# The first feed-forward of a two-layer perceiver: from three phases over all tiles to one pipeline tile by tile

## The chip, the cores and the metric

One core of one Trainium2 chip runs the whole kernel. The metric is device time in microseconds (us) of one execution. Tokens are 1024 (32 sequences of 32), the model width is 512, and a tile is 128 tokens, so there are 8 tiles.

## The reference, cut to what matters

Six sublayers follow each other; each normalises its input (no scale or shift) and adds its result to the stream. The change touches the third, the feed-forward of the first layer. In it x is the normalised input, and both products take quantised rows and ternary weights:

```python
def activation_quant(x):
    scale = 127.0 / jnp.clip(jnp.max(jnp.abs(x), axis=-1, keepdims=True), EPS, None)
    return jnp.clip(jnp.round(x * scale), -128.0, 127.0) / scale
...
def bitlinear(x, w, b):
    return jnp.einsum('bsd,fd->bsf', activation_quant(x), weight_quant(w)) + b

x + bitlinear(layernorm(gelu(bitlinear(x, w1, b1)), gamma, beta), w2, b2)
```

The hidden width is 2048. The ternary weights are made in earlier sublayers and lie in a DRAM tensor named ternary.

## The kernel before

All sublayers are blocks with one hand-written program for each engine; semaphores order them, and every block ends with all engines. The stream X stays on chip. The third sublayer is `feed_forward("f0", ...)` with biased set; the sixth is the same function without the biased parts. Its work is staged over all eight tiles.

**Up phase.** DVE (`ln_vector`) makes the roots of the input norm for all tiles, then for each tile the normed rows (L201), their largest value (L232), short steps (L234 to L239) and the rescaled rows (L241). PE turns them (`ln_tensor`, L256), ACT copies them out as integers (L267), and PE multiplies with w1 (L1782, 16 passes of 512 columns a tile). ACT takes each half out of PSUM (L1828), POOL adds b1 (L1883), and ACT runs Gelu over the tile (L1839). DVE adds b2 to X (L1934) in between. PE's order interleaves the turn of a tile with the up product of the tile before.

**Norm of the hidden rows.** For four tiles at a time (`hidden_roots`), DVE takes statistics (L1910, L1913) and short steps (L1916 to L1928), with a square root on ACT between (L1834). ACT norms a tile (L1858), POOL multiplies by gamma (L1886) and adds a quarter of beta (L1889), DVE adds the rest (L1942).

**Down phase.** For each tile DVE quantises the hidden row (L232 to L241). PE turns it in 16 pieces over four PSUM banks (L1795), ACT copies each bank out (L1873), PE multiplies with w2 (L1805, 16 passes of 512 columns), and DVE adds the result to X (L1899) and takes the statistics for the next sublayer (L170).

The loads go through SP's queue (L1757 to L1762) at the block's start. The next block begins with POOL clearing BIG (L1211) and DVE making the next roots (L182 to L195).

Of the kernel before, what the change touches and what calls it, by code (L numbers as in the profile page):

```python
# [7 lines left out]
ALU = mybir.AluOpType  # L8
ACT = mybir.ActivationFunctionType
AX_X = mybir.AxisListType.X  # L10
F32 = mybir.dt.float32
F32R = mybir.dt.float32r
BF16 = mybir.dt.bfloat16

P = 128
B, S, D = 32, 32, 512
TOK = B * S
NT = TOK // P
BPT = P // S
DC = D // P  # L20
# [6 lines left out]
F, FC = 2048, 2048 // 128  # L27
# [5 lines left out]
FP = NW // P // PIECE  # L33
EPS = 1e-5
MAGIC = 12582912.0
# [41 lines left out]
def build(nc, dram, out):  # L77
    ctx = ExitStack()
    with ctx:
        def sb(name, shape, dt=F32, stack=ctx, side="left"):  # L80

            return stack.enter_context(nc.sbuf_tensor(name, shape, dt, side=side))
# [6 lines left out]
        def sem(name):  # L89
            layer_sems.append(nc.alloc_semaphore(name))  # L90
            return layer_sems[-1]

        X = sb("X", [P, NT, D])
        BIG = sb("BIG", [P, 16 * TOK])
        HN = sb("HN", [P, 2, D])
        ident = sb("ident", [P, P])
        ones = sb("ones", [P, P])
        negm = sb("negm", [P, 1])
        masks = sb("masks", [P, 3, S])
        stats = sb("stats", [P, NT, 6])  # L100
        meanvar = sb("meanvar", [P, NT, 2])
        veps = sb("veps", [P, NT])
        sd = sb("sd", [P, NT])
        rr = sb("rr", [P, NT])
        rt = sb("rt", [P, NT])
        rstd = sb("rstd", [P, NT])
        xmax = sb("xmax", [P, NT])
        xinv = sb("xinv", [P, NT])
        xscale = sb("xscale", [P, NT])
        xdeq = sb("xdeq", [P, NT])  # L110
        wmean = sb("wmean", [P, FW])
# [44 lines left out]
        ln_count = [0]  # L156
# [10 lines left out]
        def tile_stats(dve, t, added):  # L167

            dve.wait_ge(added, t + 1)
            dve.bn_stats(stats[:, t, :], X[:, t, :]).then_inc(ln_stat, 1)  # L170
# [72 lines left out]
        def ln_scalar_root(act, use):  # L243
            act.wait_ge(ln_var, use + 1)
            act.activation(sd[:, :], veps[:, :], ACT.Sqrt).then_inc(ln_std, 1)  # L245
# [1453 lines left out]

        def feed_forward(name, use, first, biased, func, store):

            stack = ExitStack()
# [253 lines left out]
        sublayers = [  # L1958
            l0_cross,
            lambda: narrow_attention("sa", 1, float(1.0 / np.sqrt(np.float32(D // H))), 1, True, False),  # L1960
            lambda: feed_forward("f0", 2, 0, True, ACT.Gelu, False),
            lambda: narrow_attention("xa", 3, float(1.0 / np.sqrt(np.float32(D // H))), 2, False, True),
            lambda: wide_attention(4),
            lambda: feed_forward("f1", 5, 2, False, ACT.Gelu_apprx_tanh, True),
# [63 lines left out]
```

## Time and profile before

| | |
|---|---|
| median of 3 runs | 1461.63 us (1454.99 to 1462.31) |
| profiled execution | 1460.48 us |
| its span, first to last instruction | 1458.7 us |
| mean granted TensorE clock | 0.896 of full |
| busy share of the span | PE 86%, DVE 67%, ACT 47%, POOL 31% |

The shares are means over six sublayers with different limits; what the change touches lies between 720 and 903 us of the span. A granted clock of 0.50 is 1.2 GHz and 1.00 is 2.4 GHz. Busy times count the instructions of an engine; idle time in brackets behind a line of the timeline is that ahead of it, with what ended it.

### The profile page before, as it was taken

The numbers are of one execution on the slowest core, as the hardware profiler recorded it, in microseconds if no ns is written. First come the engines' busy times: TensorE is split into PE (matmuls) and PEld (weight loads), VectorE is DVE, ScalarE is ACT, GpSimd is POOL, SyncE is SP. The second block draws the span as 40 slices with busy tenths as digits, with TensorE's granted clock in tenths as the row PEclk, the third lists the DMA queues.
The fourth block names the chain that finished last, engine by engine and source line by source line (L and its number), as shares of the span: only waits on it lengthen the run. The fifth ranks groups of instructions, "written<-read, shape, count | busy, mean of one in ns | idle before, by whom it ended". The sixth has DMA issues, their size and how long they took to land. (4 is left out here: it accounts for less than half of the span.)

```text
span 1458.7 us, 17164 instructions
## 1 busy us (share of the span) xinstructions
PE 1247.9 (86%) x6258; PEld 938.0 (64%) x6274; DVE 976.6 (67%) x1567; ACT 687.6 (47%) x1198; POOL 451.9 (31%) x348
## 2 busy tenths in 40 slices
PE   5999998799999958999571265899699999899799
PEld 4666654588867846898430143578578887578555
DVE  6777786599974753358669996447676535567566
ACT  3565564688873517122165331632255513555273
POOL 1565555677830030040054762100035520000000
PEclk9999999899999988968886577877889997999899
DMA  4333431324323620010230001000111110046301
GB/s 165 126 119 118 131 103 40 82 70 123 83 71 118 245 94 0 1 37 1 72 137 0 0 1 58 1 30 1 37 47 48 44 31 14 0 173 245 116 1 58
DMA packets 64051, 103.69 MB, mean 71 GB/s; under 512 B 22400, under 2 KB 43232, under 8 KB 58848
## 3 DMA queue, kind: packets, MB, share of 16 engines
q1 hardware_dynamic: 63968, 102.59, 21.3%
q8 instruction: 51, 0.84, 0.2%
q14 instruction: 32, 0.26, 0.1%
HBM read 92.07 MB, written 10.50 MB: 70 GB/s over the span
## 5 line engine op out<-in xcount | busy, mean ns | idle before, releaser
L583 POOL TENSOR_TENSOR roped<-roped,turned 128x512 f32<-128x512 f32 x96 | 125.8, 1326 | 98.5 <-DVE turned L549 98.5
L1795 PE MATMUL PS<-ident,BIG 128*128 128x128 f32 x256 | 39.5, 321 | 72.9 <-DVE BIG L241 71.7
L256 PE MATMUL PS<-ident,HN 128*128 128x128 f32 x192 | 40.3, 355 | 69.8 <-DVE HN L201 49.6
L1795 PEld LDWEIGHTS PS<-ident,BIG 128*128 128x128 f32 x256 | 35.7, 167 | 78.2 <-issue 56.0
L256 PEld LDWEIGHTS PS<-ident,HN 128*128 128x128 f32 x192 | 29.9, 183 | 85.7 <-DVE HN L201 44.2
L549 DVE TENSOR_TENSOR roped<-PS,rope_q_sb 128x512 f32<-128x512 f32 x96 | 65.6, 683 | 16.6 <-ACT turned L489 12.6
L1211 POOL MEMSET BIG<- 128x4096 f32 x8 | 28.4, 3590 | 142.7 <-POOLq L860 110.1
L1873 ACT ACTIVATE f_hq<-PS,negm 128x512 bf16<-128x512 f32 x64 | 40.3, 690 | 67.8 <-PE PS L1795 67.7
L1782 PE MATMUL PS<-f_w,f_xq 128*128 128x512 bf16 x248 | 61.0, 400 | 10.2 <-ACT f_xq L267 9.4
L819 DVE TENSOR_REDUCE nmax<-PS 128x1 f32<-128x257 f32 x128 | 54.4, 425 | 20.9 <-PE PS L719 20.0
L1883 POOL TENSOR_TENSOR BIG<-BIG,f_b 128x2048 f32<-128x2048 f32 x8 | 37.6, 4735 | 99.0 <-DMA f_beta<-in_beta 98.4
L719 PE MATMUL PS<-kT,BIG 128*128 128x257 f32 x256 | 62.7, 389 | 2.5 <-ACT kT L783 2.5
L138 PE MATMUL PS<-wa_HT,wa_wqk 128*128 128x512 f32 x160 | 63.2, 395 | 1.6 <-DVE wa_HT_low L222 1.6
L768 ACT ACTIVATE PS<-PS,nmax 128x257 f32<-128x257 f32 x128 | 57.2, 447 | 12.8 <-DVE nmax L819 12.8
L139 PE MATMUL PS<-wa_HT_low,wa_wqk 128*128 128x512 f32 x160 | 62.8, 393 | 0.0
L140 PE MATMUL PS<-wa_HT,wa_wqk_low 128*128 128x512 f32 x160 | 62.8, 392 | 0.0
L1805 PE MATMUL PS<-f_w,f_hq 128*128 128x512 bf16 x248 | 59.2, 394 | 0.4
L1587 POOL TENSOR_TENSOR BIG<-BIG,wa_turned 128x512 f32<-128x512 f32 x32 | 46.7, 1458 | 39.6 <-DVE wa_turned L1609 39.6
L719 PEld LDWEIGHTS PS<-kT,BIG 128*128 128x128 f32 x256 | 49.3, 194 | 11.1 <-ACT kT L783 2.7
L952 PE MATMUL PS<-wa_out_w,wa_out_part 128*128 128x512 f32 x128 | 51.0, 398 | 5.8 <-DVE wa_out_part_low L989 5.4
L201 DVE TENSOR_SCALAR HN<-X,meanvar,rstd 128x512 f32<-128x512 f32 x48 | 38.0, 801 | 23.7 <-PE PS L256 23.5
L138 PE MATMUL PS<-HT,wq 128*128 128x512 f32 x128 | 52.2, 408 | 1.6 <-DVE HT_low L222 1.6
(279 smaller groups left out, 3746.6 us busy)
## 6 DMA issues: line engine op xcount, KB each, us to landing
raw<-in_ffw SPq DMA_DIRECT2D x16, 1024.0 KB, 4.9
xo_raw<-in_ffw SPq DMA_DIRECT2D x8, 1024.0 KB, 5.7
f_w<-ternary SPq DMA_DIRECT2D x4, 2048.0 KB, 10.6
wa_out_raw<-in_ffw SPq DMA_DIRECT2D x8, 1024.0 KB, 5.6
wa_raw<-in_wqk SPq DMA_DIRECT2D x20, 256.0 KB, 2.6
wq_raw<-in_wq SPq DMA_DIRECT2D x16, 256.0 KB, 2.6
kv<-in_ctx SPq DMA_DIRECT2D x32, 128.0 KB, 2.7
kt<-in_ctx SPq DMA_DIRECT2D x64, 64.0 KB, 2.6
```

What stands on the lines that cost most here:

```text
L138: pe.matmul(psum, w, x, start=(n == 0), stop=False)
L139: pe.matmul(psum, w, x_low, start=False, stop=False)
L140: ins = pe.matmul(psum, w_low, x, start=False, stop=(n == last))
L256: last = pe.transpose(PS[:, banks[t % 2], c * P:(c + 1) * P], HN[:, t % 2, c * P:(c + 1) * P], ident[:, :])
L549: return dve.tensor_tensor(by_batch(dst), by_batch(src), table(k, m), ALU.mult)
L583: added = pool.tensor_tensor(roped[:, h % 2, m, cols], roped[:, h % 2, m, cols], turned[:, m, cols], ALU.add)
L719: pe.matmul(PS[:, g, 0:L], by_batch[:, b, g * P:(g + 1) * P], kT[:, b % 2, 0:L], start=True, stop=True).then_inc(score_done, 1)
L768: act.activation(PS[:, g, 0:L], PS[:, g, 0:L], ACT.Exp, bias=nmax[:, b % 2, g:g + 1], accum_out=rsum[:, b % 2, g:g + 1]).then_inc(exp_done, 1)
L819: dve.tensor_reduce(nmax[:, b % 2, g:g + 1], PS[:, g, 0:L], AX_X, ALU.max, negate=True).then_inc(max_done, 1)
L1782: last = pe.matmul(up_banks(n)[:, f * 512:(f + 1) * 512], xq[:, d, t * P:(t + 1) * P], w1[:, d, at:at + 512], start=(d == 0), stop=(d == D ...
L1795: last = pe.transpose(PS[:, f, c * P:(c + 1) * P], hid[:, t, k * P:(k + 1) * P], ident[:, :])
L1805: last = pe.matmul(PS[:, DOWN_BANKS[t % 2], :], hq[:, t % 2, k, :], w2[:, k, :], start=(k == 0), stop=(k == FC - 1))
```

## The change

The third sublayer gets a function of its own. Prologue: ACT makes all normed rows; DVE makes their scales in three groups of tiles (0 and 1, 2 to 5, 6 and 7) and rescales the rows; PE turns the rows of a group and then a matrix of inverse scales of that group, which becomes a row operand (`qrow`). b1 is loaded as three single rows, split in a high and a low part, and enters the up product as a fifth pass for each 512 columns (`qrow` times `brow`), divided by the row scale that Gelu then multiplies by.

Loop: PE's order is the up product of tile t+1, the turn of tile t-1, the down product of tile t-1. ACT's is Gelu out of PSUM with its row sums, a Square with its row sums, the quantising pass of the tile before, and the four copies of the tile before. DVE centres a tile and multiplies by gamma in one pass, takes the variance from the Square's sums, gets the inverse root from a power on POOL with one refining step, adds beta scaled by the deviation in one pass, takes the largest value, and makes the scales. The residual of a tile two behind is added between the variance and the refining step. b2 is added to X by POOL. The turns use two PSUM banks where four were used, the down product one where two were, and the hidden rows lie in a ring of three tiles.

```diff
+def ln_roots(dve, use):
...
+    return c
+def feed_forward_normed(name, use, first):
...
+        BR = 96
+        brow = sb(name + "_brow", [BR, F], F32R, stack=stack)
+        braw = sb(name + "_braw", [BR, F], stack=stack)
+        qcols = sb(name + "_qcols", [P, NT, P], stack=stack)
+        qrow = sb(name + "_qrow", [P, NT, P], F32R, stack=stack)
+        qhigh = sb(name + "_qhigh", [P, NT], F32R, stack=stack)
...
+        ring = BIG[:, 0:3 * F].rearrange("p (n f) -> p n f", n=3)
+        rows = W[:, :, :].rearrange("p a f -> p (a f)").rearrange("p (t d) -> p t d", t=NT)
...
+        LN_BANKS, DOWN_BANK = (4, 6), 7
+        TURN_BANKS = (5, 6)
+        ROW_BANK = 5
+        GROUPS = (range(0, 2), range(2, 6), range(6, NT))
+        FH = F // 2
+        def up_bank(j):
+            return PS[:, 2 * j:2 * j + 2, :].rearrange("p b n -> p (b n)")
...
+        @block.sync
+        def _(sp):
+            sp.wait_ge(cleared, 1)
+            for r in range(0, BR, 32):
+                sp.dma_start(braw[r:r + 1, :], dram["b1"][0:1, :]).then_inc(brow_in, 16)
+            for w, w_in, i in ((w1, w1_in, first), (w2, w2_in, first + 1)):
...
+                if i == first:
+                    sp.dma_start(gamma[:, :], dram["gamma"]).then_inc(b_in, 16)
+                    sp.dma_start(beta[:, :], dram["beta"]).then_inc(b_in, 16)
+                    sp.dma_start(b2[:, :], dram["b2"]).then_inc(b2_in, 16)
+        @block.gpsimd
+        def _(pool):
+            pool.memset(braw[:, :], 0.0).then_inc(cleared, 1)
+            pool.memset(qcols[:, :, :].rearrange("p t k -> p (t k)"), 0.0).then_inc(cleared, 1)
+            pool.wait_ge(b2_in, 16)
+            pool.wait_ge(xn_done, NT)
+            for t in range(3):
+                pool.tensor_tensor(X[:, t, :], X[:, t, :], b2[:, :], ALU.add).then_inc(bias_done, 1)
+            for t in range(NT):
+                pool.wait_ge(var_done, t + 1)
+                pool.tensor_tensor(hr0[:, t:t + 1], hve[:, t:t + 1], mhalf[:, :], ALU.pow
+                                   ).then_inc(pow_done, 1)
+                if t + 3 < NT:
+                    pool.tensor_tensor(X[:, t + 3, :], X[:, t + 3, :], b2[:, :], ALU.add
+                                       ).then_inc(bias_done, 1)
+        @block.tensor
+        def _(pe):
+            def turn_input(t):
...
+            def turn_rows(g):
+                pe.wait_ge(qcols_done, g + 1)
+                if g:
+                    pe.wait_ge(qrow_done, g)
+                for n, t in enumerate(GROUPS[g]):
+                    last = pe.transpose(PS[:, ROW_BANK, n * P:(n + 1) * P], qcols[:, t, :], ident[:, :])
+                last.then_inc(qrow_turned, 1)
+            def up(t):
+                pe.wait_ge(ln_ht, use * NT + t + 1)
+                pe.wait_ge(qrow_done, 1 + (t >= 2) + (t >= 6))
+                if t == 0:
+                    pe.wait_ge(w1_in, 16)
+                    pe.wait_ge(brow_done, 1)
+                for j in range(2):
+                    if t:
+                        pe.wait_ge(gelu_done, 2 * (t - 1) + j + 1)
+                    for f in range(2):
+                        at = j * FH + f * 512
+                        out_ = up_bank(j)[:, f * 512:(f + 1) * 512]
+                        pe.matmul(out_, qrow[0:BR, t, :], brow[:, at:at + 512], start=True, stop=False)
+                        for d in range(DC):
+                            last = pe.matmul(out_, xq[:, d, t * P:(t + 1) * P], w1[:, d, at:at + 512],
+                                             start=False, stop=(d == DC - 1))
+                    last.then_inc(up_done, 1)
+            def turn(t):
+                pe.wait_ge(hq_in, t + 1)
+                for f in range(4):
+                    n = 4 * t + f
+                    if n >= 2:
+                        pe.wait_ge(ht_copied, n - 1)
+                    for c in range(4):
+                        k = 4 * f + c
...
+                    last.then_inc(ht_done, 1)
+            def down(t):
+                if t:
+                    pe.wait_ge(added, t)
+                else:
+                    pe.wait_ge(w2_in, 16)
...
+            for t in GROUPS[0]:
+                turn_input(t)
+            turn_rows(0)
+            for g in (1, 2):
+                for t in GROUPS[g]:
+                    turn_input(t)
+                turn_rows(g)
+            up(0)
+            for t in range(NT + 1):
+                if t + 1 < NT:
+                    up(t + 1)
+                if t:
+                    turn(t - 1)
+                    down(t - 1)
+        @block.scalar
+        def _(act):
+            def norm(t):
+                act.activation(rows[:, t, :], X[:, t, :], ACT.Identity, scale=rstd[:, t:t + 1],
+                               bias=nbias[:, t:t + 1]).then_inc(xn_done, 1)
+            def copy_input(t):
+                act.wait_ge(ln_turn, use * NT + t + 1)
...
+            def copy_rows(g):
...
+            def gelu(t):
+                for j in range(2):
+                    act.wait_ge(up_done, 2 * t + j + 1)
+                    act.activation(ring[:, t % 3, j * FH:(j + 1) * FH], up_bank(j), ACT.Gelu,
+                                   scale=xdeq[:, t:t + 1], accum_out=hsum[:, t, j:j + 1]
+                                   ).then_inc(gelu_done, 1)
+            def square(t):
+                act.wait_ge(mu_done, t + 1)
+                act.activation(junk[:, :], ring[:, t % 3, :], ACT.Square, bias=negmu[:, t:t + 1],
+                               accum_out=hsq[:, t:t + 1]).then_inc(square_done, 1)
+            def quantise(t):
+                act.wait_ge(scale_done, t + 1)
+                act.activation(ring[:, t % 3, :], W[:, t % 2, :], ACT.Identity, scale=hscale[:, t:t + 1],
+                               bias=posm[:, 0:1]).then_inc(hq_in, 1)
+            def copy_hidden(t):
+                for f in range(4):
+                    act.wait_ge(ht_done, 4 * t + f + 1)
+                    if t >= 2 and f == 0:
+                        act.wait_ge(down_done, t - 1)
...
+            ln_scalar_root(act, use)
+            act.wait_ge(nbias_done, 1)
+            norm(0)
+            norm(1)
+            act.wait_ge(brow_in, 48)
+            act.activation(brow[:, :], braw[:, :], ACT.Copy).then_inc(brow_high, 1)
+            norm(2)
+            norm(3)
+            copy_input(0)
+            copy_input(1)
+            copy_rows(0)
+            for t in range(4, NT):
+                norm(t)
+            for g in (1, 2):
+                for t in GROUPS[g]:
+                    copy_input(t)
+                copy_rows(g)
+            for t in range(NT + 1):
+                if t < NT:
+                    gelu(t)
+                    square(t)
+                if t:
+                    quantise(t - 1)
+                    copy_hidden(t - 1)
+        @block.vector
+        def _(dve):
+            c = ln_roots(dve, use)
...
+            c2 = Chain(dve, step_done)
+            def rows_low():
+                dve.wait_ge(brow_high, 1)
+                dve.tensor_tensor(brow[32:33, :], braw[32:33, :], brow[32:33, :], ALU.subtract
+                                  ).then_inc(brow_done, 1)
+            def scales(g):
+                ts = GROUPS[g]
+                cols = slice(ts[0], ts[-1] + 1)
+                for t in ts:
+                    dve.wait_ge(xn_done, t + 1)
+                    c2.step(dve.tensor_reduce(xmax[:, t:t + 1], rows[:, t, :], AX_X, ALU.max,
+                                              apply_absolute_value=True))
+                c2.join()
...
+                for t in ts:
+                    dve.tensor_scalar(rows[:, t, :], rows[:, t, :], xscale[:, t:t + 1], MAGIC,
+                                      ALU.mult, ALU.add).then_inc(ln_norm, 1)
+                if g == 0:
+                    dve.wait_ge(cleared, 2)
...
+            def centre(t):
+                cols = slice(t, t + 1)
+                dve.wait_ge(gelu_done, 2 * t + 2)
+                dve.tensor_scalar(negmu[:, cols], hsum[:, t, 0:1], hsum[:, t, 1:2], -1.0 / F,
+                                  ALU.add, ALU.mult).then_inc(mu_done, 1)
+                dve.wait_ge(mu_done, t + 1)
+                if t == 0:
+                    dve.wait_ge(b_in, 32)
+                if t < 2:
+                    dve.wait_ge(ln_turn, use * NT + (t + 1) * NT // 2)
+                else:
+                    dve.wait_ge(hq_in, t - 1)
+                c2.step(dve.scalar_tensor_tensor(W[:, t % 2, :], ring[:, t % 3, :], negmu[:, cols], gamma[:, :],
+                                                 ALU.add, ALU.mult))
+            def residual(t):
+                dve.wait_ge(down_done, t + 1)
+                dve.wait_ge(bias_done, t + 1)
+                dve.scalar_tensor_tensor(X[:, t, :], PS[:, DOWN_BANK, :], deq2[:, t:t + 1],
+                                         X[:, t, :], ALU.mult, ALU.add).then_inc(added, 1)
+                if t:
+                    tile_stats(dve, t - 1, added)
+            def shift(t):
+                cols = slice(t, t + 1)
+                dve.wait_ge(square_done, t + 1)
+                dve.tensor_scalar(hve[:, cols], hsq[:, cols], 1.0 / F, EPS, ALU.mult, ALU.add
+                                  ).then_inc(var_done, 1)
+                if t >= 2:
+                    residual(t - 2)
+                dve.wait_ge(pow_done, t + 1)
...
+                c2.step(dve.scalar_tensor_tensor(W[:, t % 2, :], beta[:, :], hsig[:, cols], W[:, t % 2, :],
+                                                 ALU.mult, ALU.add))
+                c2.join()
+                c2.step(dve.tensor_reduce(hmax[:, cols], W[:, t % 2, :], AX_X, ALU.max,
+                                          apply_absolute_value=True))
+                c2.join()
...
+                                  ALU.mult, ALU.mult).then_inc(scale_done, 1)
+            scales(0)
+            rows_low()
+            scales(1)
+            scales(2)
+            for t in range(NT):
+                centre(t)
+                shift(t)
+            residual(NT - 2)
+            residual(NT - 1)
+            tile_stats(dve, NT - 1, added)
...
         sublayers = [
             l0_cross,
             lambda: narrow_attention("sa", 1, float(1.0 / np.sqrt(np.float32(D // H))), 1, True, False),
-            lambda: feed_forward("f0", 2, 0, True, ACT.Gelu, False),
+            lambda: feed_forward_normed("f0", 2, 0),
             lambda: narrow_attention("xa", 3, float(1.0 / np.sqrt(np.float32(D // H))), 2, False, True),
             lambda: wide_attention(4),
             lambda: feed_forward("f1", 5, 2, False, ACT.Gelu_apprx_tanh, True),
```

Left out are allocations, the bodies that equal those of the kernel before, and the short steps between the passes. `ln_roots` is the first part of `ln_vector`, up to the roots.

## Rows read from the trace of the kernel before

**Rows 1.** Timeline at the stage's ends: start, length, engine, line, operation

```profile
720.95 0.93 SPq L1757 DMA_DIRECT2D f_w<-ternary  x2
...
729.79 4.14 PE L1782 MATMUL PS<-f_w,f_xq 128*128 128x512 bf16 x15 [0.22 <-issue]
...
899.53 1.27 DVE L170 BATCH_NORM_STATS2 stats<-X 128x6 f32<-128x512 f32 x2
...
902.36 10.46 POOL L1211 MEMSET BIG<- 128x4096 f32 x3 [32.56 <-POOLq L1971]
...
903.08 2.82 DVE L184 TENSOR_SCALAR veps<-meanvar 128x8 f32<-128x8 f32 x1
```

**Rows 2.** Windows: stretch, length, busy PE, PEld, DVE, ACT, POOL, clock, DMA, GB/s

```profile
720.90:744.70 23.80, 14.53 (x66) 7.88 (x68) 17.56 (x63) 9.18 (x10) 1.33 (x1) 0.78 0.82 320
744.70:784.50 39.80, 21.31 (x90) 9.59 (x92) 30.91 (x17) 29.60 (x25) 36.30 (x8) 0.76 0.00 0
784.50:828.50 44.00, 0.00 (x0) 0.00 (x0) 42.80 (x63) 12.83 (x9) 24.43 (x8) 0.50 0.00 0
828.50:902.40 73.90, 53.84 (x252) 35.23 (x256) 60.16 (x65) 28.94 (x36) 29.18 (x9) 0.78 0.00 1
```

**Rows 3.** DMA issues: count, KB each, median us to landing

```profile
f_w<-ternary SPq DMA_DIRECT2D x4, 2048.0 KB, 10.6
```

**Rows 4.** Groups by line, 720.9 to 902.3, ACT: busy us, mean ns, idle before

```profile
L1873 ACT ACTIVATE f_hq<-PS,negm 128x512 bf16<-128x512 f32 x32 | 21.0, 687 | 50.7 <-PE PS L1795 50.6
...
L1828 ACT ACTIVATE BIG<-PS,xdeq 128x1024 f32<-128x1024 f32 x16 | 17.2, 1111 | 4.0 <-PE PS L1782 4.0
L1858 ACT ACTIVATE BIG<-BIG,f_hroot 128x2048 f32<-128x2048 f32 x8 | 16.5, 2084 | 0.0
```

**Rows 5.** The same view, DVE

```profile
L232 DVE TENSOR_REDUCE xmax<-BIG 128x1 f32<-128x2048 f32 x8 | 18.3, 2286 | 0.3
...
L1899 DVE SCALAR_TENSOR_TENSOR X<-PS,f_deq,X 128x512 f32<-128x512 f32 x8 | 6.0, 748 | 10.9 <-PE PS L1805 10.9
...
L232 DVE TENSOR_REDUCE xmax<-HN 128x1 f32<-128x512 f32 x8 | 5.5, 686 | 0.3
...
L201 DVE TENSOR_SCALAR HN<-X,meanvar,rstd 128x512 f32<-128x512 f32 x8 | 4.4, 544 | 12.8 <-PE PS L256 12.8
...
L234 DVE TENSOR_SCALAR xmax<-xmax 128x1 f32<-128x1 f32 x16 | 2.5, 153 | 0.6
```

**Rows 6.** Timeline: POOL and DVE side by side, then a DVE pass alone

```profile
805.07 1.26 POOL L1889 TENSOR_TENSOR BIG<-BIG,f_beta 128x512 f32<-128x512 f32 x1
...
812.08 4.50 POOL L1886 TENSOR_TENSOR BIG<-BIG,f_gamma 128x2048 f32<-128x2048 f32 x1
812.18 4.42 DVE L1922 TENSOR_TENSOR f_hroot<-f_hroot 128x4 f32<-128x4 f32 x1
...
882.21 1.74 DVE L1942 TENSOR_TENSOR BIG<-BIG,f_beta 128x1536 f32<-128x1536 f32 x1
```

**Rows 7.** Timeline of PE: first feed-forward's down phase, then second's

```profile
859.38 0.15 PEld L1805 LDWEIGHTS PS<-f_w,f_hq 128*128 128x128 bf16 x1 [0.28 <-issue]
...
873.07 3.68 PE L1795 MATMUL PS<-ident,BIG 128*128 128x128 f32 x16 [4.29 <-DVE BIG L241]
...
1427.49 3.62 PE L1805 MATMUL PS<-f_w,f_hq 128*128 128x512 bf16 x16
...
1430.94 1.91 PE L1795 MATMUL PS<-ident,BIG 128*128 128x128 f32 x16
```

**Rows 8.** One line's instructions in the first sublayer: min/median/max ns

```profile
L494 ACT ACTIVATION_READ_ACCUMULATOR raw<-raw x16: 181/191/193, 36.0 to 244.8; 128x1 f32 x16
```

**Rows 9.** Window in the second feed-forward's down phase, columns as in rows 2

```profile
1415.00:1453.00 38.00, 37.79 (x229) 23.67 (x232) 25.56 (x37) 18.33 (x31) 0.00 (x0) 1.00 0.11 42
```

**Rows 10.** Timeline of ACT: a table load and what follows

```profile
795.18 1.28 ACT L1839 ACT_TABLE_LOAD   x1
796.48 1.91 ACT L1839 ACTIVATE BIG<-BIG 128x2048 f32<-128x2048 f32 x1
```

More of the change, by code:

```diff
@@ L1696, in wide_attention @@
                             wo, o_in, lambda h: dram["wo1"][:, h, :], 2)
+        def ln_roots(dve, use):
+            c = Chain(dve, ln_dve, ln_count[0])
+            dve.wait_ge(ln_stat, NT * (use + 1))
+            for t in range(NT):
+                c.step(dve.bn_aggr(meanvar[:, t, :], stats[:, t, :]))
+            c.join()
+            dve.tensor_scalar(veps[:, :], meanvar[:, :, 1], EPS, None, ALU.add).then_inc(ln_var, 1)
+            dve.wait_ge(ln_std, use + 1)
+            c.step(dve.reciprocal(rr[:, :], sd[:, :]))
+            c.join()
+            c.step(dve.tensor_tensor(rt[:, :], rr[:, :], rr[:, :], ALU.mult))
+            c.join()
+            c.step(dve.tensor_tensor(rt[:, :], rt[:, :], veps[:, :], ALU.mult))
+            c.join()
+            c.step(dve.tensor_scalar(rt[:, :], rt[:, :], -0.5, 1.5, ALU.mult, ALU.add))
+            c.join()
+            c.step(dve.tensor_tensor(rstd[:, :], rr[:, :], rt[:, :], ALU.mult))
+            c.join()
+            return c
```

115 lines of the change are left out of this document (added).

## The prediction

> **What bounds the kernel now.** I read the granted clock and span first, then the timeline of the first feed-forward, then its busy time by stretch, then its instruction groups, and last the PE and DVE lines that show the two clock levels and the port that DVE and POOL share.
>
> The stage runs from the first weight load at 720.95 to the next stage's first POOL memset at 902.36, 181.4 us [rows 1]; its last statistic ends at 900.80. The windows [rows 2] show what it spends: in 744.7 to 784.5 POOL is busy 36.3 of 39.8 us; in 784.5 to 828.5 PE does nothing for 44 us, while DVE is busy 42.8 with statistics and small steps; in the last 74 us DVE is busy 60 and PE 54. So the stage is three phases behind each other, each with another engine as its bound, and PE is empty through the middle one. The reader is to see that the loss is not slow instructions but phases that do not overlap.
>
> **What is removed.** POOL's 8 adds of b1 and 8 multiplications by gamma (one took 4.50 us [rows 6]) and its beta quarters, DVE's share of beta, its 32 hidden statistics, both roots. gamma now goes with the subtraction of the mean, beta in one DVE pass, the mean comes out of the Gelu's accumulator and the variance out of a Square. What this is worth follows from the new length of the stage, which I build in four parts: prologue, fill, eight-tile period, tail.
>
> **Prologue.** Before, PE began the first up product at 729.79, 8.8 us in. Now up(0) stands behind all eight input turns and three turns of row scales.
> - POOL first clears 2048 and 1024 columns; by 3.49 us for 4096 [rows 1] that is 2.6 us, and SP's loads wait for the first 1.7 of it. DVE's small tensor_scalar steps can be held meanwhile: in the next stage one took 2.82 us beside such a memset. Between 0 and 2.6; I take 1. The negative mean times the root, which ACT needs for its norms, is then ready at about 724.8.
> - ACT stops between norms 1 and 2 for the three one-row loads of b1, which SP issues after that memset; behind this wait stand norms 2 and 3, and so DVE's group 1. I put their landing at 727, before DVE is done with group 0 at 729.9, so it costs nothing; 5 us later it would cost about 3.
> - The weights' load took 10.6 us [rows 3]; issued some 3.5 us later, w1 lands near 736, ahead of its use. gamma, beta, b2 and w2 follow and are wanted later still; pow stands behind POOL's b2 adds, which end about 12 us before the first pow.
> - DVE: group 0 is two reductions of 0.69, six small steps at 0.19 (0.153 and the gap), two rescales of 0.54, four short copies at 0.18: 4.3 us after a first norm on ACT (about 0.8; a quarter of the 2.08 pass [rows 4] with its fixed part). rows_low is one partition but 2048 columns, 2.2 us by the 1.74 for 1536 [rows 6]. Groups 1 and 2 are 6.8 and 4.3. Sum 17.6 us, after 725.6: 743.2 [rows 5]. Three POOL adds of b2 (1.26 each [rows 6]) may hold DVE's rescales: 0 to 3.8, I take 0.8.
> - PE's last turn of rows ends at about 744.5. So up(0) starts 14.7 us later than before: what the prologue costs.
>
> **Fill.** PE comes cold: between 4.3 us (20 passes at 0.216, from 3.45 between the start of 16 and that of what follows) and 8.6 (at 0.43, the gap between two weight loads at the half clock [rows 7]); I take 6.5. The row-scale product has 96 rows of another type; nothing in these rows is like it, so it lies between one common pass and two (+0.9 a tile); I take one, as it streams the same 512 columns. Gelu on the second half ends at 752.5. Then tile 0: mean 0.25, Square 2.2, pow 0.5, X-add lock 0.7, four steps 0.8, beta 2.34, maximum 2.29, scales 0.75 give 763.4 for its scale, and the centring of tile 1 starts there.
>
> **The period.** Three loops run around a tile; the slowest sets it.
> - ACT [rows 4, 8]: two Gelu passes of 1.11 with an accumulator read each; the read overlaps, 0.1 to 0.19: 2.4. Mean on DVE, there and back 0.3. Square 2.08+0.1. Quantise 2.08. PE's first quarter turn 0.65. Four copies: 0.69 each, over four banks before; now over two, so a turn waits for the copy before the last, and a bank's round is a quarter turn 0.48, its drain 0.2 and a copy with its hand-off 0.74: 0.71 a copy, 2.85. Sum **10.5**.
> - DVE [rows 5, 6]: mean 0.2; centring 128x2048 with two SBUF inputs 2.34 (from 1.74 for 1536 columns, and 0.07 for the scalar); 0.2; residual 0.75; statistics 0.64 (two in 1.27 [rows 1]); four steps 0.8; beta 2.34; maximum 2.29; scales 0.75. Sum **10.3**.
> - PE [rows 7]: 20 up passes 4.3, turns paced by the copies about 3.4, down 3.45 of which 0.75 lies beside the last copy: **10.4** at the full clock.
>
> Three loops within 2% of each other; none can hide the others' hand-offs, so I take **10.8**.
>
> Unknown prices. pow on POOL: a POOL add is 4.5 us at 2048 columns and 1.26 at 512, so one column costs some 0.2 as an add; pow can't be below that and I bound it above by a whole 4.5. Under it lie residual and statistics (1.4 us) from tile 2 on; I take 0.5, hidden, because one column is nearest to the lower row. If it were 4.5, each tile would be 3.1 longer. The X add behind it holds DVE's short steps with two inputs, as one of them took 4.42 beside a 4.50 POOL operation [rows 6]; on tiles 0 to 4, at most 1.26, after the cover about 0.4. down waits for the residual of the tile before (one bank): it is done about 1 us after the Square, and down comes 5 us after it, so this wait costs nothing while the period is below some 14.
>
> **Turns and the clock.** In the second feed-forward PE alternates 16 turns (1.91) and 16 passes (3.62) at a granted clock of 1.00 (2.4 GHz) for 38 us [rows 7, 9]; in the first, after 4.3 us of idleness, the same turns take 3.68. The Trainium skill ("TensorE: Matmul & The Clock Gate", Part 4: PE-mode transpose) says that transposes don't get the full clock. By it the result would be that of rival 5; the trace disagrees, with 1.91 at clock 1.00.
>
> **Sum.** Tile 1's centring at 763.4; PE waits some 7 us before the first hidden turn and comes cold, +2: 765.4. Six periods, 64.8: tile 7's at 830.2. Tail: mean and Square 2.4, then hve, residual and statistics 1.6, four steps 0.8, beta and maximum 4.6, scales 0.9, quantise 2.1, turns 3.9, down 3.4, residual and statistics 1.4: 851.3 (none of it overlaps, it is one tile's chain). Before: 900.80. Gain 49.5 us, minus 0.4 for a Gelu-to-square-root table switch that the next stage's start now needs but hides beneath its 2.82 us wait: 49 to 49.5. The profiled execution took 1460.48 (span 1458.7), so 1411; the median shown is 1461.63, 1.15 above it: **1412**.
>
> **Rivals.**
> 1. *PE at 1.2 GHz throughout (slower).* Place: the period. up 8.6, turns to the last copy 4.9, down 6.9 less 0.75 beside that copy: 19.65 a tile, +8.85 in six periods = 53, and 7 more in fill and tail: 1472. With that fill and tail it decides from 17.9 a tile on ((49.5-7)/6 above 10.8). For it: the down phase before has a mean clock of 0.78, and a gap of 4.29 us was followed by slow turns [rows 2, 7]. Against: at half clock PE has no gap at all, and a PE without gaps stood at 1.00 [rows 9]. 4%.
> 2. *Table switches.* If Square is not in Gelu's table, each tile has two loads of 1.28 [rows 10]: ACT's loop 13.1, +2.3 x 7.5 = 17: 1429. For it: the trace has no Square, and loads each time Gelu and Sqrt change places. Against: Identity and Copy cost none beside Gelu. 8%. The Trainium skill ("ScalarE: Activation LUTs", Table sets: the hidden batching unit) names relu, copy, identity and abs as in every set, not Square; it prices a switch at about 2.66 us with a drain, by which this rival would be an estimated 1450; in the trace the next activation starts 0.02 us behind the load [rows 10].
> 3. *pow or the port sets DVE's loop.* pow above 1.4 us, or POOL kept out by DVE's two-input passes: period 12.5 to 13.9: 1424 to 1434. 10%.
> 4. *The hand-offs don't overlap* (a wait that I misread ties tile t+1's Gelu to tile t's copies): one tile's chain (up 4.3, Gelu 2.4, mean 0.3, Square 2.2, shift and scales 8.0, quantise 2.1, turns 3.5, down and residual 4.2) is 27 us, 14 to 16 a tile at half overlap, +19 to +31: 1431 to 1443. 5%.
> 5. *The turns alone run at half clock*: 3.68 for 16, with their copies +1 a tile: 1419. Against: 1.91 at clock 1.00 [rows 7, 9]. 2%.
> 6. *No change worth measuring*: 1 in part, some tiles at half clock, mean period 17 to 19, some 1454 to 1465. 3%.
>
> **How the numbers follow.** My forecast has 68%. Its own range: period 10.3 to 11.9 (-3 to +7), prologue -4 to +5, fill and tail -3 to +5, not all at once, hence 1404 to 1426. Reaching to rivals 2 and 3 gives **1402 to 1434**. 0.5%, about what a measurement here can tell from no change, is 7.3 us: slower needs over 1469: rival 1. Same is rival 6 and what lies beyond the long end of 4. Faster 0.92, same 0.04, slower 0.04.
>
> **What would show it.** Right: up(0) near 744.5; POOL's one-column pow every 10.8 us; Square about 2.1 with no table load between; granted clock above 0.95 from 775 to 835; last statistic near 851; PE's loop waiting less than 1 us a tile. Wrong: table loads in the tile loop, PE passes 0.43 apart in tiles 3 to 6, DVE's short steps over 1 us after tile 5, or a prologue beyond 750.

## The result, and the profile after

The changed kernel takes **1404.03 us** (median of 4 runs, 1400.82 to 1407.05) against 1458.31 us (median of 4, 1453.66 to 1462.31) of the kernel before: a ratio of **0.963**, 95% interval 0.959 to 0.967, 54.3 us less. The forecast was 1412, in 1402 to 1434, so the sum was 8 us too long. Of the 8, 3.3 lie in the start: the forecast counts from 1461.63, and the kernel before now has a median of 1458.31. Its direction and most of its terms held, but not the reason that the first section of the prediction gives for the loss before, as the experiments show.

For all kernels I measure the stage from DVE's aggregate of this stage's input statistics to that of the next stage's. Before it took 181.4 us [rows 1]; in the profiled execution of after (1400.82 us, span 1398.8) it runs from 722.56 to 847.30, **124.7 us**: 56.7 less. Outside the stage the code is the same, and the four executions of the kernel before differ by up to 8.7 us; the rest of the difference between the two profiled executions lies there.

Windows of after: prologue, fill, six periods, tail (columns as in rows 2):

```profile
722.50:745.30 22.80, 8.43 (x40) 6.89 (x41) 19.73 (x61) 14.49 (x20) 6.61 (x5) 0.58 0.74 289
745.30:762.30 17.00, 14.36 (x62) 6.22 (x61) 9.53 (x14) 8.94 (x13) 1.80 (x2) 0.97 0.00 1
762.30:825.20 62.90, 56.84 (x291) 31.18 (x292) 59.54 (x89) 53.06 (x66) 8.26 (x10) 0.95 0.00 1
825.20:847.20 22.00, 14.26 (x67) 8.18 (x64) 13.00 (x20) 11.45 (x12) 0.55 (x1) 0.84 0.00 1
```

In the third line PE is busy 56.8, DVE 59.5 and ACT 53.1 of 62.9 us; before, the longest stretch had 54, 60 and 29 of 74 [rows 2]. POOL's busy time in the stage falls from 91.2 (the four windows of rows 2 added) to 17.2.

The timeline of PE in after shows what clock it had when the tile loop began:

```profile
729.49 1.97 PE L1829 MATMUL PS<-ident,f_W 128*128 128x128 f32 x8 [9.18 <-DVE f_W L1999]
...
736.57 3.54 PE L1829 MATMUL PS<-ident,f_W 128*128 128x128 f32 x16 [4.67 <-DVE f_W L1999]
739.94 0.60 PE L1838 MATMUL PS<-ident,f_qcols 128*128 128x128 f32 x4
742.76 0.94 PE L1829 MATMUL PS<-ident,f_W 128*128 128x128 f32 x4 [2.22 <-DVE f_W L1999]
744.17 1.11 PE L1829 MATMUL PS<-ident,f_W 128*128 128x128 f32 x4 [0.47 <-DVE f_W L1999]
...
745.36 0.78 PE L1853 MATMUL PS<-f_brow,f_qrow 96*128 96x512 f32 x1
...
746.86 0.58 PE L1853 MATMUL PS<-f_brow,f_qrow 96*128 96x512 f32 x1
...
747.97 0.58 PE L1853 MATMUL PS<-f_brow,f_qrow 96*128 96x512 f32 x1
...
809.24 1.04 PE L1867 MATMUL PS<-ident,BIG 128*128 128x128 f32 x8
...
829.54 3.86 PE L1867 MATMUL PS<-ident,BIG 128*128 128x128 f32 x16 [3.88 <-ACT BIG L1930]
```

16 turns at 736.57 take 3.54 us, near the half-clock time of rows 7 (3.68). The four behind them take 0.60, which is the full clock, before any product with weights. After 2.22 us of idleness the turns are slow again, four in 0.94 and in 1.11, and so is the first block of up(0): its row pass and four common passes take 1.50. The granted clock is 0.50 from 744.1 to 745.3 and 1.00 from 747 to 760. From the second block on a row pass starts every 1.11 us, five passes a block, so a row pass costs what a common one does (0.22). Inside the loop 8 turns take 1.04 (full clock); in the tail, after 3.88 us of idleness, 16 take 3.86.

The timeline of one loop tile on DVE, one without POOL's add to X beside it:

```profile
804.75 0.20 DVE L2014 TENSOR_SCALAR f_negmu<-f_hsum 128x1 f32<-128x1 f32 x1
804.99 2.35 DVE L2023 SCALAR_TENSOR_TENSOR f_W<-BIG,f_negmu,f_gamma 128x2048 f32<-128x2048 f32 x1
...
807.32 0.74 DVE L2029 SCALAR_TENSOR_TENSOR X<-PS,f_deq,X 128x512 f32<-128x512 f32 x1
...
808.58 0.20 DVE L2042 SCALAR_TENSOR_TENSOR f_hr<-f_hr,f_hve 128x1 f32<-128x1 f32 x1
...
811.78 2.29 DVE L2054 TENSOR_REDUCE f_hmax<-f_W 128x1 f32<-128x2048 f32 x1
...
814.80 0.21 DVE L2014 TENSOR_SCALAR f_negmu<-f_hsum 128x1 f32<-128x1 f32 x1
```

A tile's centring starts with the step on L2014; the interval below is the time from one tile's centring to the next one's. No line has idle time ahead of it (no bracket), and the next tile starts 10.05 later. The five tiles with that add have intervals of 10.43 to 11.15 us. A part of this is the hold seen in the timeline of tile 0:

```profile
754.56 0.56 POOL L1815 TENSOR_TENSOR f_hr<-f_hve,f_mhalf 128x1 f32<-128x1 f32 x1 [10.73 <-DVE f_hve L2037]
...
755.08 1.28 POOL L1818 TENSOR_TENSOR X<-X,f_b 128x512 f32<-128x512 f32 x1
...
755.16 1.22 DVE L2042 SCALAR_TENSOR_TENSOR f_hr<-f_hr,f_hve 128x1 f32<-128x1 f32 x1 [0.68 <-POOL f_hr L1815]
```

The power takes 0.56 us. POOL's add then holds a DVE step on one column until it is done: 1.22 us for a step of 0.20.

### The profile page after: what moved, and what is told of

Its sections match the earlier page's. It is cut to its first block and busy times, and to the rows that moved or that the text cites. A ratio compares the mean times of both kernels' runs of the same rounds, so it can differ in the third digit from the quotient of the medians.

```text
span 1398.8 us, 17279 instructions
## 1 busy us (share of the span) xinstructions
PE 1249.1 (89%) x6314; PEld 934.9 (67%) x6314; DVE 927.0 (66%) x1544; ACT 696.2 (50%) x1230; POOL 377.9 (27%) x342
## 5 line engine op out<-in xcount | busy, mean ns | idle before, releaser
L256 PE MATMUL PS<-ident,HN 128*128 128x128 f32 x160 | 34.3, 362 | 61.8 <-DVE HN L201 50.2
L549 DVE TENSOR_TENSOR roped<-PS,rope_q_sb 128x512 f32<-128x512 f32 x96 | 65.7, 684 | 18.2 <-ACT turned L489 12.6
L256 PEld LDWEIGHTS PS<-ident,HN 128*128 128x128 f32 x160 | 25.2, 185 | 75.3 <-DVE HN L201 43.8
L819 DVE TENSOR_REDUCE nmax<-PS 128x1 f32<-128x257 f32 x128 | 54.4, 425 | 21.3 <-PE PS L719 20.5
L421 PE MATMUL PS<-roped,wr 128*64 128x512 f32 x192 | 46.9, 625 | 4.2 <-POOL roped L583 4.2
L952 PE MATMUL PS<-xo_w,xo_part 128*128 128x512 f32 x128 | 50.3, 393 | 0.4 <-ACT xo_w L964 0.4
L953 PE MATMUL PS<-wa_out_w_low,wa_out_part 128*128 128x512 f32 x128 | 50.6, 396 | 0.0
L954 PE MATMUL PS<-wa_out_w,wa_out_part_low 128*128 128x512 f32 x128 | 50.5, 395 | 0.0
L139 PE MATMUL PS<-HT_low,wq 128*128 128x512 f32 x128 | 50.2, 392 | 0.0
L140 PE MATMUL PS<-HT,wq_low 128*128 128x512 f32 x128 | 50.2, 392 | 0.0
L954 PE MATMUL PS<-xo_w,xo_part_low 128*128 128x512 f32 x128 | 49.8, 389 | 0.0
## 6 DMA issues: line engine op xcount, KB each, us to landing
f_w<-ternary SPq DMA_DIRECT2D x4, 2048.0 KB, 10.4
```

What stands on the lines that cost most here:

```text
L139: pe.matmul(psum, w, x_low, start=False, stop=False)
L140: ins = pe.matmul(psum, w_low, x, start=False, stop=(n == last))
L256: last = pe.transpose(PS[:, banks[t % 2], c * P:(c + 1) * P], HN[:, t % 2, c * P:(c + 1) * P], ident[:, :])
L549: return dve.tensor_tensor(by_batch(dst), by_batch(src), table(k, m), ALU.mult)
L819: dve.tensor_reduce(nmax[:, b % 2, g:g + 1], PS[:, g, 0:L], AX_X, ALU.max, negate=True).then_inc(max_done, 1)
L952: pe.matmul(bank, c, w[:, h, :], start=(h == 0), stop=False)
```

## The experiments

The stage, and the time of each kernel:

| kernel | stage, us | time, us |
|---|---|---|
| before | 181.4 | 1458.31 (median of 4) |
| after | 124.7 | 1404.03 (median of 4) |
| 1 before, POOL's passes left out | 130.1 | 1409.11 (median of 4) |
| 2 as 1, POOL works for nobody | 179.2 | 1454.22 (one run) |
| 3 before, POOL's passes on DVE | 177.5 | 1454.23 (median of 10) |
| 4 after, POOL with one add more a tile | 159.1 | 1434.37 (one run) |
| 5 after, without b2's adds | 120.9 | 1397.62 (one run) |
| 6 after, PE order turn, down, up | 167.7 | 1446.98 (one run) |
| 7 after, up(0) earlier | 121.1 | 1398.20 (median of 4) |
| 8 after, without the beta pass | 124.1 | 1399.71 (one run) |
| 9 after, three pieces left out | 114.8 | 1389.56 (one run) |
| 10 after, three mends together | 117.4 | 1393.04 (median of 5) |

A ratio to before, where one is given, is to executions of the kernel before made beside that run (medians 1456.89 to 1460.95).

**1. The staged kernel without POOL's passes.**

```diff
-    pool.tensor_tensor(hid[:, t, :], hid[:, t, :], b1[:, :], ALU.add).then_inc(b1_done, 1)
...
-    pool.tensor_tensor(hid[:, t, :], hid[:, t, :], gamma[:, :], ALU.mult).then_inc(hg_done, 1)
...
-    pool.tensor_tensor(hid[:, t, 0:POOL_BETA], hid[:, t, 0:POOL_BETA], beta[:, 0:POOL_BETA], ALU.add)
```

> The kernel before, with POOL's three passes a tile (b1, gamma, its quarter of beta) left out and nothing else changed; b1, gamma and a quarter of beta are not applied. Theory A, the stage was long because its three phases stand behind each other: only the first phase was POOL's, so the stage falls from 181 us to about 165 to 175. Theory B, POOL's passes themselves were the cost, by their length and by the port that they hold against DVE's short steps and adds: the hidden statistics start as the up phase ends, the steps of 4.2 to 4.4 us fall to 0.17, and the stage falls by 35 to 45, to about 140.

Gelu then waits for the copies out of PSUM in place of the add. Measured: 1409.11 us, ratio 0.966 (0.962 to 0.970), stage 130.1. The program of the three phases is as it was, and 51.3 of the 56.7 us are gone. PE still stands empty ahead of the first hidden turns, for 24.61 us (to 790.15); in run 2 it is 52.43 (to 826.22).

**2. The same, with POOL's passes of the same size put back on a spare tile that nobody reads or waits for.**

```diff
+    pool.tensor_tensor(spare[:, :], gamma[:, :], b1[:, :], ALU.add).then_inc(b1_done, 1)
...
+    pool.tensor_tensor(spare[:, 0:POOL_BETA], gamma[:, 0:POOL_BETA], b1[:, 0:POOL_BETA], ALU.add)
```

> The kernel before without POOL's passes on the path, as in the first run, but with passes of the same sizes at the same places into a spare tile that nobody waits for. If the port alone makes the cost, the stage returns to 165 to 180. If the cost was the wait for POOL's results, it stays near 130.

Measured: stage 179.2. DVE waits for nothing that POOL makes; 49.1 of the 51.3 us come back all the same. The windows over the stage, of run 1 and then of run 2:

```profile
720.90:851.00 130.10, 81.93 (x416) 46.39 (x416) 104.13 (x204) 78.83 (x80) 0.00 (x0) 0.84 0.15 59
```

```profile
722.00:901.20 179.20, 91.36 (x408) 53.03 (x416) 159.02 (x204) 80.18 (x80) 91.12 (x24) 0.72 0.11 43
```

DVE does the same 204 instructions in 104.1 and in 159.0 us. The groups by line show which got longer; run 1 first (busy, then mean ns):

```profile
L1900 DVE BATCH_NORM_STATS2 f_hst<-BIG 128x6 f32<-128x512 f32 x32 | 19.2, 678 | 0.0
L232 DVE TENSOR_REDUCE xmax<-BIG 128x1 f32<-128x2048 f32 x8 | 18.3, 2286 | 0.3
...
L1924 DVE TENSOR_TENSOR X<-X,f_b 128x512 f32<-128x512 f32 x8 | 4.9, 686 | 0.0
L201 DVE TENSOR_SCALAR HN<-X,meanvar,rstd 128x512 f32<-128x512 f32 x8 | 4.4, 545 | 7.8 <-PE PS L256 7.7
```

```profile
L1939 DVE TENSOR_TENSOR X<-X,f_b 128x512 f32<-128x512 f32 x8 | 22.1, 2836 | 0.0
...
L1915 DVE BATCH_NORM_STATS2 f_hst<-BIG 128x6 f32<-128x512 f32 x32 | 19.2, 676 | 0.0
L232 DVE TENSOR_REDUCE xmax<-BIG 128x1 f32<-128x2048 f32 x8 | 18.3, 2286 | 0.3
...
L201 DVE TENSOR_SCALAR HN<-X,meanvar,rstd 128x512 f32<-128x512 f32 x8 | 12.5, 1568 | 5.5 <-PE PS L256 5.5
```

The statistics and the reductions keep their time; adds with two inputs and scalings with one do not. And the timeline of run 2, at two short DVE steps:

```profile
807.17 4.49 POOL L1888 TENSOR_TENSOR f_spare<-f_gamma,f_b 128x2048 f32<-128x2048 f32 x1
...
807.27 4.43 DVE L1921 TENSOR_SCALAR f_hroot<-f_hmv 128x4 f32<-128x4 f32 x1
...
813.09 4.50 POOL L1888 TENSOR_TENSOR f_spare<-f_gamma,f_b 128x2048 f32<-128x2048 f32 x1
...
813.26 4.36 DVE L1929 TENSOR_SCALAR f_hroot<-f_hroot 128x4 f32<-128x4 f32 x1
```

A step on four columns ends when POOL's pass does: both end at 811.7 and at 817.6. This is waiting, booked as busy time.

**3. Staging kept, the same passes on DVE; nothing is left out.**

```diff
+    dve.tensor_tensor(hid[:, t, :], hid[:, t, :], b1[:, :], ALU.add).then_inc(b1_done, 1)
...
+    dve.tensor_tensor(hid[:, t, :], hid[:, t, :], gamma[:, :], ALU.mult).then_inc(hg_done, 1)
+    dve.tensor_tensor(hid[:, t, :], hid[:, t, :], beta[:, :], ALU.add).then_inc(hb_done, 1)
```

> The kernel before with the adds of b1, the multiplications by gamma and the whole of beta given to DVE; nothing is left out. Off POOL the stage without this work took 130; DVE gets 8 passes of 2.3 in the up phase, of which ACT's loop of 4.4 a tile hides about half, and 2.9 more a tile in the down phase, which DVE already sets: about 160, 21 below before. If the staging were the cost, it would stay near 180; if moving the work off POOL were all that the change does, it would come near 125.

Measured: ratio 0.998 (0.996 to 1.000), stage 177.5, not about 160: a miss. Groups by line of this run:

```profile
L1945 DVE TENSOR_TENSOR BIG<-BIG,f_beta 128x2048 f32<-128x2048 f32 x8 | 18.3, 2292 | 0.3
L1893 DVE TENSOR_TENSOR BIG<-BIG,f_b 128x2048 f32<-128x2048 f32 x8 | 18.3, 2290 | 20.2 <-DMA f_beta<-in_beta 12.0 <-ACT BIG L1833 8.2
...
L1943 DVE TENSOR_TENSOR BIG<-BIG,f_gamma 128x2048 f32<-128x2048 f32 x8 | 18.2, 2281 | 0.0
```

Against run 1 DVE has 18.3 + 18.2 + (18.3 - 14.0 for the part of beta that it had there) = 40.8 us more to do, and 20.2 us of idleness ahead of the b1 adds. 12.0 of it is a wait for the load of beta, which the add does not read: in this edit the first add waits for the four vectors' loads together, and DVE could not make the rows of later tiles meanwhile (PE idles 9.77 us for them, to 748.08). That wait can be the larger part of the miss; an estimate without it is 177.5 less at most 12.0, some 165, still 40 above the pipeline. So taking the passes off POOL pays little if they are simply done on DVE in its place.

**4. The pipeline with one add of 128x2048 a tile on POOL, into a spare tile that nobody waits for.**

```diff
+    pool.tensor_tensor(extra[:, :], gamma[:, :], beta[:, :], ALU.add).then_inc(extra_done, 1)
```

> The changed kernel with one more POOL add of 128x2048 behind each power, into a spare tile that nobody reads or waits for. If POOL's passes cost by the port that they hold against DVE, each tile is up to 3.5 us longer (4.5 less the 1.4 of residual and statistics, plus waits of later powers): 25 to 30 us on the stage, 125 to about 150. If they cost only by being waited for, the stage stays at 125.

Measured: stage 159.1, +34.3. The interval is 14.53 in the five tiles that also have the X add and 13.68 behind them, where after has 10.48 in the mean. Group of DVE's first step behind the power:

```profile
L2049 DVE SCALAR_TENSOR_TENSOR f_hr<-f_hr,f_hve 128x1 f32<-128x1 f32 x8 | 33.2, 4153 | 1.3 <-POOL f_hr L1817 1.3
```

33.2 us for eight steps on one column; in after they take 5.7. That is 27.5 of the 34.3.

**5. The pipeline without POOL's adds of b2.**

```diff
-    pool.tensor_tensor(X[:, t, :], X[:, t, :], b2[:, :], ALU.add).then_inc(bias_done, 1)
...
-    dve.wait_ge(bias_done, t + 1)
```

> The changed kernel without POOL's eight adds of b2 (left out of the result). If these adds hold DVE through the shared port, its first short step after the power falls from 1.2 and 0.7 to 0.2 in tiles 0 to 4, the rescales of the last group from 1.4 to 0.4 each, and the stage shortens by 3 to 5 us, less what PE's loop of 10.36 takes back (0.1 a tile). If they only fill DVE's waits, under 1 us.

Measured: stage 120.9, -3.8. The first centring comes 26.3 us after the stage's start, where after has 29.3, and the first interval is 9.55 instead of 10.46; these two make the whole 3.8. Of the 3.0, 2.5 are an earlier start of up(0) and 0.5 its length: its four blocks take 4.3 here, at the full clock, and 4.8 in after. The last five intervals are 10.35 each and add up to what they do in after (51.7): with the add gone from DVE's loop, PE's sets the pace.

**6. PE's order turned round.**

```diff
     for t in range(NT + 1):
-        if t + 1 < NT:
-            up(t + 1)
         if t:
             turn(t - 1)
             down(t - 1)
+        if t + 1 < NT:
+            up(t + 1)
```

> The changed kernel with PE's order turn, down, up in place of up, turn, down. If the loop holds because the up product lies beside Square and quantise, it now stands in the ring Gelu, Square, quantise, turn, down, up: 16.5 us a tile in place of 10.4, stage about 161, and PE's gaps of over 4 us bring the clock down at times, which adds 0 to 10. If one engine alone sets the period (DVE's 10.45), the order makes no difference: stage 125.

Measured: stage 167.7, interval 17.1 to 18.1. The timeline of PE in it:

```profile
795.97 1.04 PE L1855 MATMUL PS<-f_w,f_xq 128*128 128x512 bf16 x4
802.66 3.78 PE L1867 MATMUL PS<-ident,BIG 128*128 128x128 f32 x16 [5.66 <-ACT BIG L1930]
806.28 3.62 PE L1879 MATMUL PS<-f_w,f_hq 128*128 128x512 bf16 x16
```

With up last PE idles 5.66 us a tile while a tile's norm is made, and pays the idleness a second time: the 16 turns behind it take 3.78. The order alone is worth 43 us (167.7 against 124.7).

**7. up(0) and Gelu of tile 0 ahead of the last group's turns.**

```diff
     for g in (1, 2):
         for t in GROUPS[g]:
             turn_input(t)
         turn_rows(g)
-    up(0)
+        if g == 1:
+            up(0)
```

> The changed kernel, with the up product of tile 0 placed on PE behind the second group's turns in place of behind the third's, and its Gelu likewise on ACT. If the prologue is what the first centring waits for, that centring comes about 5 us earlier (DVE's scales end 2 us before PE's last turn) and the stage is 5 us shorter, about 120. If the loads or DVE's scales set the first centring, or the tiles behind take the gain back, 0 to 1 us.

Measured: 1398.2 us, ratio to before 0.958 (0.954 to 0.963), stage 121.1, -3.7 of the 5 expected. up(0) starts 18.4 us after the stage's start instead of 22.8, and the first centring comes 4.1 earlier; the next interval is 11.37 and gives 0.9 back.

**8. The pipeline without DVE's beta pass.**

```diff
-    c2.step(dve.scalar_tensor_tensor(W[:, t % 2, :], beta[:, :], hsig[:, cols], W[:, t % 2, :],
-                                     ALU.mult, ALU.add))
```

> The changed kernel without DVE's pass that adds beta (left out of the computation), 2.35 us of DVE less a tile. Theory of three near-equal loops (PE 10.35, ACT's ring 10.05, DVE 10.45 with POOL's b2 adds): the interval between centrings falls from 10.48 only to PE's 10.35; what is gained comes from fill and tail, where the pass stands in one tile's chain (2.35 each), so the stage falls by 5 to 6 us, from 124.7 to about 119. Rival, DVE alone sets the interval: it falls by 2.4 to about 8.1 in six tiles, and the stage by about 19, to 106.

Measured: stage 124.1, -0.6. The last four intervals are 10.35 to 10.36, so the rival, DVE as the only bound, is out; but the 5 to 6 us of fill and tail did not come either. The fill did get 2.4 shorter (the first interval is 8.07, after's is 10.46) and lost 1.7 ahead of it: in this execution up(0) began 0.5 later and took 6.0 in place of 4.8, its first two blocks being slow. The tail stayed, 22.0 against 21.9, and its timeline, ACT's and PE's lines, says why:

```profile
828.14 3.86 PE L1867 MATMUL PS<-ident,BIG 128*128 128x128 f32 x16 [3.88 <-ACT BIG L1930]
...
831.80 4.73 PE L1879 MATMUL PS<-f_w,f_hq 128*128 128x512 bf16 x16
...
832.63 2.08 ACT L1930 ACTIVATE BIG<-f_W,f_posm,f_hscale 128x2048 f32<-128x2048 f32 x1
...
836.37 1.04 PE L1867 MATMUL PS<-ident,BIG 128*128 128x128 f32 x8
```

Tile 7's quantised row is ready at 834.7, but PE is busy with tile 6, at the slow clock after its 3.88 us gap, until 836.4.

**9. The pipeline without b2's adds, the row product and the beta pass.** The cut of the row product:

```diff
-    pe.matmul(out_, qrow[0:BR, t, :], brow[:, at:at + 512], start=True, stop=False)
```

> The changed kernel without b2's adds on POOL, without the row product in up (4 of 20 passes) and without the beta pass on DVE (all three left out of the computation). PE's loop is then 9.5 us a tile, DVE's under 8, ACT's ring stays. Theory of three loops: the interval falls to ACT's 10.05 and no further, the stage to 113 to 115 us. Rival, PE was the only other bound: 9.5 a tile and a stage of about 110.

Measured: stage 114.8; the last four intervals are 10.00, not 9.5. The lines of DVE and ACT at the end of one:

```profile
811.76 0.21 DVE L2054 TENSOR_SCALAR f_hscale<-f_hinv,f_hrstd 128x1 f32<-128x1 f32 x1
812.02 1.11 ACT L1913 ACTIVATE BIG<-PS,xdeq 128x1024 f32<-128x1024 f32 x1
813.01 0.20 ACT L1913 ACTIVATION_READ_ACCUMULATOR BIG<-PS,xdeq 128x1 f32 x1
813.11 1.11 ACT L1913 ACTIVATE BIG<-PS,xdeq 128x1024 f32<-128x1024 f32 x1
...
814.35 0.21 DVE L2008 TENSOR_SCALAR f_negmu<-f_hsum 128x1 f32<-128x1 f32 x1 [2.37 <-ACT BIG L1913]
```

DVE now idles 2.37 us a tile for Gelu. With runs 5, 8 and 9 the three loops are told apart: DVE's 10.45 with its held step and 10.05 without (tile 5 of after), PE's 10.35, ACT's ring 10.0.

**10. Three mends together; nothing is left out.** up(0) early as in 7; POOL's add to X behind the beta pass, so that it runs beside DVE's reduction; three banks for the turns.

```diff
+    pool.wait_ge(step_done, beta_step[t])
+    pool.tensor_tensor(X[:, t, :], X[:, t, :], b2[:, :], ALU.add).then_inc(bias_done, 1)
...
-    TURN_BANKS = (5, 6)
+    TURN_BANKS = (4, 5, 6)
```

> The changed kernel with tile 0's up product early, POOL's adds of b2 moved behind the beta pass so that they run beside DVE's reduction, and three turn banks in place of two; nothing is left out. Early up gave 3.7 us and no b2 adds 3.9 on the stage; a third bank should take 0.3 of PE's 10.36 in each of six to seven tiles. Sum: stage 115 to 118 in place of 125, kernel about 1395. If the b2 adds still hold DVE there, or ACT's ring of 10.05 binds at once, 119 to 121.

Measured: **1393.04 us**, ratio to before 0.956 (0.953 to 0.958), stage 117.4, interval 9.93 in the last four: faster than both kernels. Of the 7.3 us that the stage loses against after, 5.5 lie ahead of the first centring, 1.0 in the seven intervals and 0.8 behind them; which mend gives which part is not told apart. The timeline shows the add without its cost, since the reduction is not held (2.29, as elsewhere):

```profile
752.91 2.29 DVE L2045 TENSOR_REDUCE f_hmax<-f_W 128x1 f32<-128x2048 f32 x1
752.96 1.27 POOL L2080 TENSOR_TENSOR X<-X,f_b 128x512 f32<-128x512 f32 x1 [3.29 <-DVE f_W L2041]
```

## Why the prediction was right, and where it was not

**What bounds the kernel now: this step failed.** It says that the loss is not slow instructions but phases that do not overlap. Run 1 keeps the phases and needs 130.1 us; run 2 returns POOL's traffic alone, and the stage is at 179.2. So 49 of the 51 us come back with POOL's traffic alone, by DVE instructions that last longer while POOL runs: they were most of the loss. The row that shows it was quoted for something else: a four-column step of 4.42 us beside a POOL pass of 4.50 [rows 6], where such a step takes 0.15 to 0.20. The largest sign stood in the groups of before:

```profile
L1934 DVE TENSOR_TENSOR X<-X,f_b 128x512 f32<-128x512 f32 x8 | 22.2, 2839 | 0.0
```

Run 1 does the same eight adds in 4.9. "DVE is busy 42.8 with statistics and small steps" was taken for work, but five short steps take 15.0 of it (806.56 to 822.40), 0.16 or 0.17 each in run 1. The four windows of rows 2 have 151.4 us of busy DVE, and run 1, in which DVE does the same, 104.1; the difference, 47 us, is near the 51.3 by which the stage is longer. The Trainium skill ("SBUF — State Buffer", Who interferes with whom) says that a DVE instruction with two SBUF inputs, against a GpSimd instruction that reads SBUF, or one in a two-port mode shuts GpSimd out or is shut out by it for the whole instruction, and that a reduction never contends. The runs agree: adds 2836 ns in place of 686, scalings 1568 in place of 545, reductions 2286 in both.

The total still came out near, because it was built from the new stage's length and not from what is removed; the wrong reading enters no term of the sum, and the sum's coming out is no support for it. Both readings ask for the same thing, POOL's passes gone. Run 3 shows that this alone, with the passes on DVE, is worth 4 us (at most 16 by the estimate without its wait for beta). The change makes the pieces cheaper: b1 becomes PE passes at 0.22 each, gamma rides on the centring, and mean and variance on ACT's accumulators, so that DVE's busy time in the stage (the four windows of after added) is 101.8 us with everything computed, less than run 1's 104.1 with those pieces left out. What the overlap adds to this is not told apart. In run 1 PE still stands empty for 24.6 us, but run 1 also leaves out work that the pipeline does, so the 5.4 us between them is not the price of the phases, and no run does the cheaper pieces phase by phase. That the pipeline needs its overlap is shown by run 6, 43 us.

**Prologue.** up(0) forecast 23.55 us after the stage's start, measured 22.80. It is near by luck, as two errors beneath it cancel. POOL's three adds of b2 held DVE for 2.5 (up(0) at 20.3 in run 5), where I took 0.8 of a bound of 3.8. And DVE's work on the three groups and b1's low part, summed to 17.6, took 14.9 without the held time (726.73 to 744.52, less 2.9). The memset held one step for 0.9 (taken 1), and the wait for b1's rows cost nothing, as forecast.

**Fill: mis-sized.** "PE comes cold" was right, but not its price: 6.5 us taken, 4.8 measured, one block of 1.50 at the half clock and three of 1.11. The +2 for a cold first hidden turn was 0.7, and it came an interval later: 11.15 against 10.45. Tile 1's centring was 4.7 us ahead of the forecast, counted from the stage's start, the largest part of the miss: 0.8 from the prologue, 1.7 from up(0), 2.0 from that turn, and the rest from small steps. That PE slows after a gap was right (3.78 after 5.66 in run 6, 3.86 after 3.88 in the tail). up(0) took 4.3 in run 5 and 6.0 in run 8, so this term varies between executions.

**The period.** Forecast 10.8 (ACT 10.5, DVE 10.3, PE 10.4); measured 10.48. The loops were 10.0, 10.45 and 10.35: three near-equal loops, as said, but their hand-offs hide better than allowed for. The residual, the power (0.55, taken 0.5), the row pass and the hold of the X add (0.5 to 1.0 in tiles 0 to 4; 0.4 taken, 1.26 the bound) all lie in their bounds; by run 5 the hold costs 0.9 in tile 0 and at most 0.1 in the others. Six periods: 1.9 us of the miss.

**Tail.** 20.5 to the last statistic, forecast 21.1. Two paths end within 0.3 us of each other, where the forecast has one: tile 7's own chain, whose quantised row is ready at 837.31, and PE, slow after its gap, which gets to that tile's turns at 837.62. The timeline of after:

```profile
835.22 2.09 ACT L1930 ACTIVATE BIG<-f_W,f_posm,f_hscale 128x2048 f32<-128x2048 f32 x1 [1.09 <-DVE f_hscale L2064]
...
837.62 1.04 PE L1867 MATMUL PS<-ident,BIG 128*128 128x128 f32 x8
```

So a shorter chain alone gains nothing there, as run 8 shows.

The three differences, 4.7, 1.9 and 0.6, make the 7.2 by which the stage's gain, 56.7, is over the forecast 49.5.

**The rivals.** PE at 1.2 GHz throughout: not so, 0.95 in the periods; run 6 shows how near it lies, with 17.1 to 18.1 a tile where 17.9 was named as the point of no gain, and its 1446.98 is still under 1458.31. Table switches: two loads in the whole stage, none between Gelu and Square. The power: 0.55. Port: held steps, but of 1.2 us. Hand-offs overlap. Turns at half clock: 1.04 us for 8 inside the loop. Here the Trainium skill ("TensorE: Matmul & The Clock Gate", Part 4: PE-mode transpose) is again not borne out: turns run at the full clock, and in the prologue the clock had risen by 739.94 with nothing but turns ahead of it in the stage.

**The signs.** Table loads, slow passes and held steps late in the loop, the signs of being wrong, did not show. The granted clock from 775 to 835 is 0.94, just under the 0.95 named: the stretch takes in PE's gap of 3.88 us in the tail.

## What to carry to other kernels

Read DVE's busy time beside POOL's before calling it work: compare the mean of a line while POOL runs with the same shape elsewhere, and look for steps on a few columns that last as long as a POOL pass. A POOL pass of 4.5 us that nobody waits for cost 3.3 to 4.1 us a tile here; a shorter one, placed beside a DVE reduction, held nothing. To price a piece before redesigning a stage, leave it out of the old kernel first, then put its traffic back without its result: the two runs told cause from structure where the profile's shares did not.

## What the runs showed of the hardware

- POOL's power on one column of 128 took 0.55 us, against 1.27 for its add of 512 columns and 4.50 for 2048.
- A memset on POOL held a DVE scaling (1.11 us in place of 0.17, at 723.24 in after), but not the reciprocal and the products behind it (0.17 to 0.20).
- Square, Gelu and Identity follow each other on ACT without a table load: two loads in the stage of after, at the root and at the first Gelu.
